# Two graph-attention layers on one core: adjacency cast by DMA, wide additions per head, and 130/128-column products in the first layer

**Profile.** One profiled execution on the slowest core, in us unless ns is written; L12 is line 12 of the kernel. 1 busy time (PEld: TensorE's weight loads), 2 busy tenths in 40 slices (PEclk: granted clock), 3 DMA queues, 4 the chain that ended last, 5 costly groups with the idle time before them and its releaser, 6 DMA issues. The chain is left out here.

```text
span 2457.6 us, 58353 instructions
## 1 busy us (share of the span) xinstructions
PE 2393.1 (97%) x23701; PEld 1646.8 (67%) x23701; DVE 1666.0 (68%) x4738; ACT 1489.3 (61%) x2392; POOL 242.5 (10%) x305
## 2 busy tenths in 40 slices
PE   6898999999999999999999989999999999999999
PEld 3544999999999999999744445555544444444444
DVE  6678999999999999999965233333433344444553
ACT  3368888888888888877533344443444444444552
POOL 0000000000000000000000011111111211232331
PEclk9999999999999999999999999999999999999999
DMA  8876384848484848453164165555666677889996
GB/s 224 188 227 160 110 197 136 197 135 200 136 196 135 199 135 198 134 130 113 33 145 95 56 142 137 137 146 139 160 153 160 169 180 186 191 202 217 230 236 139
DMA packets 749230, 393.46 MB, mean 160 GB/s; under 512 B 479384, under 2 KB 707488, under 8 KB 746912
## 3 DMA queue, kind: packets, MB, share of 16 engines
q1 hardware_dynamic: 744720, 381.33, 62.8%
q10 hardware_dynamic: 4240, 8.39, 1.1%
HBM read 182.46 MB, written 91.29 MB: 111 GB/s over the span
## 5 line engine op out<-in xcount | busy, mean ns | idle before, releaser
L1058 PE MATMUL bank<-xs,mask 128*128 128x129 f16 x16384 | 969.2, 220 | 21.4 <-DVE mask L1167 18.6
L1058 PEld LDWEIGHTS bank<-xs,mask 128*128 128x128 bf16 x16384 | 950.4, 97 | 40.5 <-DVE mask L1167 32.9
L1096 ACT ACTIVATE sign<-f2b,f 128x512 bf16<-128x512 f32 x1024 | 670.8, 714 | 152.9 <-DVE mask L1167 148.5
L1670 PE MATMUL bank<-v,pT 128*128 128x512 f16 x3072 | 688.4, 379 | 0.3 <-DMA pT<-third_row 0.3
L1167 DVE TENSOR_SCALAR mask<-sign,qm 128x512 bf16<-128x512 bf16 x2048 | 601.4, 349 | 11.1 <-PE bank L1058 0.7
L1670 PEld LDWEIGHTS bank<-v,pT 128*128 128x128 f16 x3072 | 300.2, 98 | 332.8 <-DMA pT<-third_row 0.8
L1643 PE MATMUL bank<-hT 128*128 128x512 f16 (+3 forms) x1728 | 365.4, 361 | 2.3 <-PEq L1267 2.3
L1705 ACT ACTIVATE e_row<-bank 128x512 f32<-128x512 f32 (+2 forms) x136 | 76.1, 559 | 463.0 <-DVE cmax L1773 462.9
L1157 DVE TENSOR_TENSOR sign<-sign,aT 128x1024 bf16<-128x1024 bf16 x512 | 351.1, 686 | 6.2 <-ACT sign L1096 6.2
L1773 DVE CUSTOM_DVE_ANT_0 pr<-bank,neg 128x512 f32<-128x512 f32 (+3 forms) x144 | 93.0, 646 | 374.6 <-PE bank L1643 374.2
L1643 PEld LDWEIGHTS bank<-hT 128*128 128x128 f16 x1728 | 165.7, 98 | 180.4 <-issue 2.8
(11 more groups left out here) (165 smaller groups left out, 1522.5 us busy)
## 6 DMA issues: line engine op xcount, KB each, us to landing
stage<-in_adj_dram SPq DMA_DIRECT2D x128, 512.0 KB, 4.9
adj_scratch<-row_bf SPq DMA_DIRECT2D x128, 256.0 KB, 2.9
neg<-adj_scratch SPq DMA_DIRECT2D x256, 128.0 KB, 2.6
e_scratch<-e_col SPq DMA_DIRECT2D x112, 256.0 KB, 2.4
pr<-e_scratch SPq DMA_DIRECT2D x15, 1024.0 KB, 5.7
y_scratch<-x_in SPq DMA_DIRECT2D x32, 256.0 KB, 4.4
f2b<-f_scratch SPq DMA_DIRECT2D x32, 256.0 KB, 4.3
y<-y_scratch SPq DMA_DIRECT2D x8, 1024.0 KB, 5.8
```

Of the source, the lines that this page charges most:

```text
L1058: op = nc.tensor.matmul(slot(h % 2, i), mask[:, t4, br, it * P:(it + 1) * P], xs[:, h, bass.ds(q * 4 + t4, 1), br, pt, 0:XW].rearrange("p ...
L1096: last = nc.scalar.activation(sign[:, q % 2 * 2 + u, j, :], f2b[:, h % 2, :], ACT.Sign, bias=k.f12[:, h, bass.ds(q * 4 + 2 * u + j, 1)])
L1670: last = nc.tensor.matmul(bank[6 + t % 2][:], pT[:, g // 2, a, g % 2 * 4 + j, :], v[:, b, g * 4 + j, :], start=(g == 0 and j == 0 and a == b),
```

**Old kernel.**

- median of 3 runs: 2462.37 us (2460.13 to 2463.53)
- profiled execution: 2459.44 us, span 2457.6 us
- TensorE busy, products: 2393.1 us (97%)
- TensorE busy, weight loads: 1646.8 us (67%)
- VectorE busy: 1666.0 us (68%)
- ScalarE busy: 1489.3 us (61%)
- GpSimd busy: 242.5 us (10%)
- `attend0`: from about 224 us to about 1215 us of the span

**Task.**

```python
# x: (4096, 512) float32, adj: (4096, 4096) float32 of 0 and 1
# layer 0: attention with 4 heads of 128 columns
support = (x @ weight).reshape(N, H, 128).transpose(1, 0, 2)
f1 = einsum('hnd,hdo->hn', support, weight_u)[:, None, :]
f2 = einsum('hnd,hdo->hn', support, weight_v)[:, :, None]
logits = f1 + f2
w = where(logits >= 0, logits, 0.2 * logits)
masked = w * adj[None]
mask = masked != 0
attn = softmax(where(mask, masked, -1e30), axis=-1) * mask
out = einsum('hij,hjd->hid', attn, support)          # heads side by side: (4096, 512)
x = layernorm(x + out + bias + x @ proj_w + proj_b)
# layer 1: one head
h = x @ edge_w
edge_att = softmax(where(adj > 0, h @ h.T, -9e15), axis=1)
combined = softmax(x @ node_w, axis=0) * edge_att
x = layernorm(x + (adj * combined) @ (x @ weight1) + bias1)
```

**Change tried.** Three things in one.

- The adjacency is no longer loaded, converted by ScalarE and stored. GpSimd's queue issues DMAs from DRAM to DRAM that cast float32 to bf16, four for each chunk of 512 rows, each of 512 x 1024 elements. Those of chunk 0 start in `front` once the first 26 tiles of y are stored.
- Reading out a head: ScalarE now copies and scales both branches (eight activations of 128x130 instead of four of 128x129), VectorE adds them in one operation and forms the inverse denominator in three small ones, ScalarE multiplies with it (four activations of 128x128), and VectorE adds the head into y in one operation. The accumulators are free once ScalarE has read them.
- Both denominator columns (high and low) stand beside the high half of the support, so the products are 130 and 128 columns wide instead of 129 and 129.

```diff
-XW = DH + 1
-XP = DH + 2
+XW = DH + 2
+XP = DH + 4
@@ front, SyncE
-            def load_pair(p):
-                ...
-            def store_pair(p):
-                ...
             def turn_quad(q):
-                for u in range(2):
-                    sp.wait_ge(bf_stored[u], q * 16 + 16)
+                sp.wait_ge(k.cast[0][q * NK // NQ], 16)
@@ front, GpSimd
+            pool.wait_ge(y_stored[0], (NT - LATE) * 16)
+            for i in range(NK):
+                if i:
+                    pool.wait_ge(mm, NT + CAST_STEP * i)
+                nc.gpsimd.dma_start(bf_dram[0:IC, i * N // NK:(i + 1) * N // NK],
+                                    adj[0:IC, i * N // NK:(i + 1) * N // NK]).then_inc(k.cast[0][i], 16)
             pool.wait_ge(l1_local, 2)
@@ attend0
-    READ_AT = (3, 3, 6, 3)
-
-    ADD_AT = {(0, 5): H - 1, (2, 4): 0, (3, 0): 1, (3, 5): 2}
+    READ_AT = (3, 3, 6, 4)
+
+    SCALE_AT = {(0, 6): H - 1, (1, 6): 0, (3, 1): 1, (3, 7): 2}
+    ADD_AT = {(0, 6): H - 1, (2, 4): 0, (3, 1): 1, (3, 7): 2}
@@ read_out
+        for br in range(2):
+            for i in range(IT):
+                last = nc.scalar.activation(part[:, br, i, :], slot(h % 2, br * IT + i), ACT.Copy,
+                                            scale=k.expo[:, 2 + br, h, bass.ds(c * IT + i, 1)])
+        last.then_inc(s["part_done"], 1)
+
+    def scale_part(act, c, h):
+
+        act.wait_ge(s["den_done"], (c * H + h) * 3 + 3)
         for i in range(IT):
-            last = nc.scalar.activation(part[i], slot(h % 2, i), ACT.Copy,
-                                        scale=k.expo[:, 2, h, bass.ds(c * IT + i, 1)])
-        last.then_inc(s["part_done"], 1)
+            last = nc.scalar.activation(part[:, 0, i, 0:DH], part[:, 0, i, 0:DH], ACT.Copy, scale=dinv[:, i:i + 1])
+        last.then_inc(s["part_scaled"], 1)
@@ combine
-        for i in range(IT):
-            last = nc.vector.scalar_tensor_tensor(
-                out=part[i], in0=slot(h % 2, IT + i),
-                scalar=k.expo[:, 3, h, bass.ds(c * IT + i, 1)], in1=part[i],
-                op0=ALU.mult, op1=ALU.add)
-        last.then_inc(s["sum_done"], 1)
+        nc.vector.tensor_tensor(out=part[:, 0], in0=part[:, 0], in1=part[:, 1], op=ALU.add
+                                ).then_inc(s["sum_done"], 1)
@@ denominator, inverse
+        nc.vector.scalar_tensor_tensor(out=dinv[:], in0=part[:, 0, :, DH], scalar=1e-30, in1=part[:, 0, :, DH + 1],
+                                       op0=ALU.max, op1=ALU.add).then_inc(s["den_done"], 1)
...
+        nc.vector.tensor_scalar(dinv[:], dinv[:], ratio, None, ALU.mult).then_inc(s["den_done"], 1)
@@ add_head
-        for i in range(IT):
-            ys = y[:, i, h * DH:(h + 1) * DH]
-            last = nc.vector.scalar_tensor_tensor(out=ys, in0=part[i][:, 0:DH], scalar=dinv[:, i:i + 1],
-                                                  in1=ys, op0=ALU.mult, op1=ALU.add)
-        last.then_inc(s["y_added"], 1)
+        ys = y[:, :, h * DH:(h + 1) * DH]
+        nc.vector.tensor_tensor(out=ys, in0=part[:, 0, :, 0:DH], in1=ys, op=ALU.add).then_inc(s["y_added"], 1)
@@ attend0, GpSimd
+            for c in range(1, NIC):
+                for i in range(NK):
+                    n = (c - 1) * NK + i
+                    if n >= 2:
+
+                        pool.wait_ge(s["mask_free"], (n - 1) * NT * H // NK + FREE0)
+                    nc.gpsimd.dma_start(bf_dram[c * IC:(c + 1) * IC, i * N // NK:(i + 1) * N // NK],
+                                        adj[c * IC:(c + 1) * IC, i * N // NK:(i + 1) * N // NK]
+                                        ).then_inc(k.cast[c % 2][i], 16)
@@ products
-                            op = nc.tensor.matmul(slot(h % 2, i), mask[:, t4, br, it * P:(it + 1) * P],
-                                                  xs[:, h, bass.ds(q * 4 + t4, 1), br, pt, 0:XW].rearrange(
+                            w = (XW, DH)[pt]
+                            op = nc.tensor.matmul(slot(h % 2, i)[:, 0:w], mask[:, t4, br, it * P:(it + 1) * P],
+                                                  xs[:, h, bass.ds(q * 4 + t4, 1), br, pt, 0:w].rearrange(
@@ chunk, TensorE
-                    pe.wait_ge(s["sum_done"], c * H + h - 1 + SUM0)
+                    if c * H + h >= 2:
+                        pe.wait_ge(s["part_done"], c * H + h - 1)
@@ signs, ScalarE
-                if c < NIC - 1 and (h, q) in PAIRS:
-                    to_bf(c + 1, PAIRS.index((h, q)))
```

More of the change, by code:

```diff
@@ L60 @@
 OPEN = 2
-PAIR_FROM, PAIR1, STORE1 = 18, (24, 27), (28, 30)
-PAIR2 = (1, 4, 7, 10, 13, 15, 18, 20, 23, 25)
+CAST_STEP = 3
+NK = 4
 KEYS = [[2 * (t - BEHIND), 2 * (t - BEHIND) + 1] if BEHIND <= t < BEHIND + 8 else
@@ L147, in front @@
     m = Map(nc, k.at + (X_BYTES + 31) // 32 * 32)
-    shared_at = m.at
-    k.stage = m("stage", [P, 2, IT, 2 * P], FP32, 4)
-    k.row_bf = m("row_bf", [P, 2, IT, 2 * P], BF16, 2)
     aT_at = m.at
@@ L160, in front @@
     arg = m("arg", [P, 2, H, NT], FP32, 4)
-    den = m("den16", [P, H, NT, 4], F16, 2)
     wuv = m("wuv", [P, KT * 2 * H], FP32, 4)
@@ L175, in front @@
     assert m.at <= nc.sbuf_usable_end, m.at
-    w0T = nc.alloc_sbuf_tensor_at("w0T", [P, H, D], FP32, offset=shared_at)
+    assert m.at <= k.attend_at + 25 * 1024, m.at
+    den = nc.alloc_sbuf_tensor_at("den16", [P, H, NT, 4], F16, offset=k.attend_at + 25 * 1024)
     m = Map(nc, aT_at)
     rows = m("rows", [P, NR, 2, D], F16, 2)
+    w0T = m("w0T", [P, H, D], FP32, 4)
+    assert m.at <= aT_at + NT * IC
     m = Map(nc, aT_at + NT * IC)
@@ L206, in front @@
     y_stored = [sem(f"p0_y_stored{i}") for i in range(2)]
-    bf_stored = [sem(f"p0_bf_stored{i}") for i in range(2)]
-    stage_in = [sem(f"p0_stage_in{i}") for i in range(2)]
+    k.cast = [[sem(f"cast{u}_{i}") for i in range(NK)] for u in range(2)]
     aT_in = sem("p0_aT_in")
-    scaled, x_high, x_low, mm, y_done, s_hi, s_lo, f_ps, f_done, bf_done = (sem("p0_" + n) for n in (
-        "scaled", "x_high", "x_low", "mm", "y_done", "s_hi", "s_lo", "f_ps", "f_done", "bf_done"))
+    scaled, x_high, x_low, mm, y_done, s_hi, s_lo, f_ps, f_done = (sem("p0_" + n) for n in (
+        "scaled", "x_high", "x_low", "mm", "y_done", "s_hi", "s_lo", "f_ps", "f_done"))
     steps, local_done, g_out, arg_done, e_done, fac_done, f2_ps, f2_sb, f2_out, l1_local, l1_out = (
@@ L217, in front @@
     y_t = y0_dram.rearrange("(t p) d -> p t d", p=P)
-    adj_r = adj.rearrange("(c i p) n -> p c i n", i=IT, p=P)
-    bf_r = bf_dram.rearrange("(c i p) n -> p c i n", i=IT, p=P)
     START = [sum(GROUPS[:g]) for g in range(len(GROUPS))]
@@ L256, in denominators @@
     def denominators(dve, t):
-        slots = k.xs[:].rearrange("p h t a b n -> p h (t a b) n")
-        return nc.vector.tensor_copy(slots[:, :, t * 4:(t + 8) * 4, DH],
-                                     den[:, :, t:t + 8, :].rearrange("p h t c -> p h (t c)"))
+        slots = k.xs[:].rearrange("p h t a b n -> p h (t a) (b n)")
+        return nc.vector.tensor_copy(slots[:, :, t * 2:(t + 8) * 2, DH:DH + 2],
+                                     den[:, :, t:t + 8, :].rearrange("p h t (a b) -> p h (t a) b", a=2))
     k.open_high, k.open_low, k.open_den = high, low, denominators
@@ L318, in _ @@
                     store_y(Y_AT.index(t))
[L319 to L323, removed]
             for y in range(len(Y_AT), NT - LATE):
                 store_y(y)
-                if y in (NT - LATE - 9, NT - LATE - 1):
-                    store_pair(2 if y < NT - LATE - 1 else 3)
             sp.wait_ge(f2_sb, 1)
             sp.dma_start(f2_dram, f2r).then_inc(f2_out, 16)
-            store_pair(4)
             for t in range(NT - LATE, NT):
                 store_y(t)
-            store_pair(5)
             sp.wait_ge(w_low, 8)
@@ L340, in _ @@
                     "i p -> (i p)").partition_broadcast(P)).then_inc(k.f2_in[h], 16)
-            for i in range(len(PAIR2)):
-                store_pair(6 + i)
-                if i == 3:
+            for q in range(NQ):
+                if q == NQ // 2:
                     sp.wait_ge(l1_local, 2)
-                if i >= 3:
-                    turn_quad(i - 3)
-            for q in range(len(PAIR2) - 3, NT // 4):
                 turn_quad(q)
@@ L515, in finish_keys @@
                                      ).then_inc(f_done, 1)
[L517 to L523, removed]
             def copy_turned(t):
@@ L563, in _ @@
                     copy_turned(t - NR + 1)
-                if t in PAIR1:
-                    to_bf(PAIR1.index(t))
             for key in KEYS[NT - LATE]:
@@ L571, in _ @@
             nc.scalar.activation(f2r, f_bank[0][:, 0:P], ACT.Copy).then_inc(f2_sb, 1)
-            to_bf(2)
             act.wait_ge(arg_done, 1)
@@ L575, in _ @@
                                  arg[:].rearrange("p a h t -> p (a h t)"), ACT.Exp).then_inc(e_done, 1)
-            to_bf(3)
             act.wait_ge(arg_done, 2)
@@ L580, in _ @@
```

(79 more changed lines are left out.)

**Effect.** Faster: a run takes 1.1% less time than it did.

| | before | after |
|---|---|---|
| median | 2461.41 us (2460.13 to 2463.53, 4 runs) | 2432.81 us (2432.56 to 2435.56, 4 runs) |
| ratio | | 0.9885, 95% interval 0.9868 to 0.9903 |
| profiled execution, span | 2457.6 us | 2433.7 us |

Faster by 28.6 us; the interval of the ratio is 24 to 32 us. The two traces differ by 23.9 us, less than the medians, as the profiled execution before was 2.0 us under the median of its kernel and the one after 2.8 us over.

A forecast was written before the change was run, and what follows sets the result against it. TensorE's loads and products in the first attention were taken as the floor, held up a little by VectorE. Of 22 us of waits 17 come back, 3 are charged: 2462 - 17 + 3 = 2448 us, range 2428 to 2478.

The forecast's parts named there:

- 17 us of waits for masks given back: First attention: of roughly 22 us of TensorE waits for VectorE's masks that come back head after head, 17 us are regained.
- nothing for the products: First attention's products: 130 + 128 columns are the same 258 as 2 x 129, so TensorE gets no gain.
- 3 us lost in the front: End of the front: casts start only after the first y stores, so some 6 us of slack may go; 3 us charged.
- TensorE's loads and products are the floor and VectorE holds them up again and again: First attention: weight loads busy 950.4 us, idle 40.5 us, of which 32.9 us wait for VectorE's masks.
- The saving of VectorE: Read-out of each head in the first attention: 1.2 us less VectorE work, 37 us over 32 heads, more than its waits.
- The old sets of four operations: Read-out per head: VectorE's four additions of the branches and four into y cost 1.2 us each set.
- the wide sum: Read-out per head: one of two wide VectorE operations replacing the sets of four, about 0.62 us each.
- ScalarE had room: First attention: ScalarE loses 117.0 us of conversions and gains eight small activations per head, some 77 us.
- casts slowing VectorE or landing late: GpSimd's casts land late or slow masks a per cent or two; stage opens 10 us late, about 2480 us; slower 0.24.

**Why the direction and the range were right and the size was half of the truth.**

The forecast was 2448 us, 14 us less than before: 17 us of waits for masks given back, nothing for the products, 3 us lost in the front (the stage ahead of the first attention). Measured were 28.6 us by the medians, and 24.0 us by the traces, all within the first attention: about 20 us came with VectorE's lighter read-out of each head, 4.3 us with the widths of the products, and none with the casts.

**The main cause, read rightly: VectorE's time in reading out a head.** The step was that TensorE's loads and products are the floor and VectorE holds them up again and again. With the old read-out put back into the kernel after, the kernel took 2459.1 us instead of 2432.8, no better than before, and the stage 986.0 us instead of 962.9. With two idle additions of VectorE per head and the new read-out left alone it took 2455.0 us, the stage was 18.9 us longer, and the weight loads' idle time went from 24.6 to 43.5 us. So VectorE's time makes about 19 of the 23.1 us. The other 4.2 us stay open: putting the old read-out back also delays the release of the accumulators and moves its steps to their former places in the stage.

**The size of that term was near, partly by luck.** The forecast had 17 us. Between two kernels with the casts and 129/129 columns, one with the old and one with the new read-out, the stage went from 987.3 to 967.2 us, 20.1 us: 15.0 us of idle loads in the heads between, 3.8 us of idle loads in the first and the last head, and 1.3 us of busy loads. Some 2 to 3 us of it (an estimate, 0.09 us in each of 24 to 32 heads) go with the new layout of the support and the accumulators and not with the read-out. The saving of VectorE was put at 1.2 us a head, 37 us in all; by the timelines it is 0.78 us against the kernel before (2.70 to 1.92 us) and 0.85 us against the old read-out in the kernel after (2.77 to 1.92 us), 25 to 27 us. The old sets of four operations cost 1.16 and 1.05 us rather than 1.2, and the wide sum 0.73 us rather than 0.62.

**How two nearly equal limits share this.** VectorE makes a pair of mask tiles in 1.65 us when it is behind, and TensorE consumes one in 1.85 us before and 1.83 after. Over the 16 pairs of a head VectorE has 3.2 us to spare for other work before, and 2.9 after. Before, the sums and the inverse took 1.65 us and the additions into y 1.05. The third head of a chunk has one of each, 2.70 us, and TensorE never waited in it (29.61 us). The fourth has two additions, 3.75 us, and it took 30.79 us; the first and second carry the moments of the layer norm (30.38 and 31.05 us). So the waits came in three heads of four. After, the fourth head has 1.29 + 2 x 0.60 = 2.49 us, under the 2.9, and runs without a wait (29.31 us); of the middle heads only the second, with moments, still loses over a microsecond (30.66 us).

**The step that failed: the products were given no gain, because 258 columns are 258 columns.** With nothing but the widths changed in the kernel after, the weight loads were busy for 949.1 us at 129 and 129 columns, for 949.0 us at 130 and 130, and for 942.3 us at 130 and 128. The last difference is 0.41 ns a product on average, and one column is 0.417 ns at the granted clock of 2.4 GHz: 129 columns cost as much as 130, so the products before were 260 columns a pair instead of 258. The sum lacked this term: 4.3 us of the stage (967.2 to 962.9 us), 5.0 us by the medians. It was worth that only because VectorE had been relieved in the same change. With the old read-out the same columns (and the new layout) shortened the stage by 1.3 us, and 6.9 of the 8.2 us that the loads saved turned into idle time (40.8 to 47.7 us). The Trainium skill, "TensorE: Matmul & The Clock Gate", section "Wait — 56ns, not 53.3ns?", gives warm products back to back their columns at 2.4 GHz plus about 2.5 ns. By that rule 129 columns make 56.3 ns, an estimate. Here, where each product has a weight load of its own, the heads without a wait took 57.2 ns a product at 130/128 columns (29.31 us for 512) and 57.7 ns at 129/129 (29.52 us), so the measured pace is a little slower, and the step at odd widths is on top of the rule.

**The charge of 3 us for the front failed too.** Its reason was that the late casts would use up the slack behind the last transposition. That transposition was done at 198.8 us instead of 217.2. The attention's first weight load came at 223.9 us, and at 225.0 to 227.3 us in five further kernels with this front (but for the small copies of the denominators in two of them), against 226.8 before. So the front neither lost nor surely won: 0 where 3 were charged. With 20.1 + 4.3 instead of 17, and nothing charged, the sum comes to 24.4 us, less 0.4 us by which the stage with the casts alone was longer: the 24.0 us of the traces. The medians have 4.6 us more, which leaves the traces' figure at the lower edge of the interval; what makes executions differ by that much stays open.

**ScalarE had room, as said.** 112 idle copies of the size of the old conversions, added to the kernel after, left the stage at 962.5 us. The transfers of the real conversions were not put back beside the new read-out, so what they would cost there is not shown.

**The rival that did not come: casts slowing VectorE or landing late.** With the casts alone added to the kernel before, the time was 2459.45 us, ratio 0.9997 (0.9987 to 1.0007). The masks took 345 ns each against 349 before, and a cast of 512 x 1024 elements landed 10.4 us after its issue (median in the kernel after), with a chunk of some 120 us to land four. The Trainium skill, "SBUF — State Buffer", section "SBUF: two separate sides", warns that a DMA issued from GpSimd may wait for descriptors while VectorE holds the shared port. Here VectorE was busy 99% of the time, and whatever the casts waited for, the kernel's time did not show it; no run isolates the port.

**What to carry to other kernels.**

Where two engines run at 99% with slots between them, the busy share names neither as the limit: compare the one's pace when it catches up with its pace when it is tied, and add up its extra work in each round, not on average over rounds, against that difference. Time one step of an engine from its start to the start of the next, as the ends overlap. A gain on one of two nearly equal limits turns into waits on the other, so price parts of a change together and in order (here 1.3 us for the columns on the old read-out, 4.3 us after the read-out was made cheaper). Where a float16 product has an odd number of columns, price it as the next even one, and try an odd extra column beside another one; other types and widths than 128 to 130 were not run.

**What the runs showed of the hardware.**

A float16 product of 129 columns took as long as one of 130, each with a weight load of its own: the 16,384 loads were busy for 949.1 and 949.0 us, against 942.3 us when half of the products were 128 wide and the others 130. In the kernel before, casting the adjacency by DMA from DRAM to DRAM took 67 MB of float32 loads, 34 MB of stores and the conversions (117 us of them in the attention) away from SBUF and ScalarE, and the traffic in the middle of the stage fell from 165 to 95 GB/s. A tied pair still took 1.85 us, the loads were busy for 950.4 us as before, and a mask took 345 ns instead of 349.
